# Row sums out of the product, an earlier split for the second head, and inverse roots on ScalarE in a two-layer transformer and state-space kernel

### What is the reference?

```python
x = _layernorm(x + _L0_attn_ref(x, ...))   # 16 heads of 16, causal
x = _layernorm(x + _L0_ffn_ref(x, ...))    # 16 heads of 128 with rotary, then a mixture of 4 experts
x = _layernorm(x + _L1_attn_ref(x, ...))   # state-space layer, 16 states
x = _layernorm(x + _L1_ffn_ref(x, ...))    # mixture of 8 experts
...
# _L0_attn_ref
scores = jnp.einsum('bhqd,bhkd->bhqk', q, k) * scale
scores = jnp.where(causal[None, None], scores, jnp.finfo(scores.dtype).min)
probs = jax.nn.softmax(scores, axis=-1)
attn = jnp.einsum('bhqk,bhkd->bhqd', probs, v)
attn = jnp.transpose(attn, (0, 2, 1, 3)).reshape(B, S, H)
return jnp.einsum('bsh,oh->bso', attn, w_o)
...
# _layernorm
return (x - m) / jnp.sqrt(v + eps)
```

### Which lines change?

First attention, groups 0 to 2: the padding columns of `val` are 1 instead of 0, so that the weighing product itself holds the row sums of the unscaled exponentials in its spare rows. ScalarE copies the product to `unscaled`; one matmul with `spread` brings each head's sum to that head's rows; ScalarE makes the inverse as exp(-ln x), and GpSimd multiplies. The exponentials of these groups no longer ask for an accumulator. Group 3 keeps the way of before. Queries, keys and the sums of the group before move to other steps: queries from 3 to 1, keys from 5 to 3, the sums' matmul from 2 to 5.

Second attention: head 1's high parts are made by ScalarE ahead of the loop, its low parts by VectorE after the first two maxima; the projection of head 3 moves to steps 0 and 2 of head 1.

Norms: all inverse roots are exp(-0.5 ln x) by ScalarE, in place, and no power by GpSimd; two loads of ScalarE's table are added for it in the later stages. The diff leaves out the same substitution at the other norms.

```diff
--- before.py
+++ after.py
...
@@ -151,15 +149,19 @@
                 else:
                     own.mark(ins)
 
-        def pool_rstd(pool, n, tiles):
-            pool.wait_ge(sem("var_ready"), n)
-            pool.tensor_tensor(rstd[:, tiles], var_eps[:, tiles], power[:, 0, tiles],
-                               ALU.pow).then_inc(sem("rstd_ready"), 1)
-
-        def pool_rstd_twice(pool, n, tiles):
-            pool.wait_ge(sem("var_twice"), 2 * n)
-            pool.tensor_tensor(twice[:, :, tiles], twice[:, :, tiles], power[:, :, tiles],
-                               ALU.pow).then_inc(sem("rstd_ready"), 1)
+        def root(act, x, n):
+
+            act.activation(x, x, ACT.Ln).then_inc(sem("rstd_log"), 1)
+            act.wait_ge(sem("rstd_log"), n)
+            act.activation(x, x, ACT.Exp, scale=-0.5).then_inc(sem("rstd_ready"), 1)
+
+        def act_rstd(act, n, of, tiles):
+            act.wait_ge(sem("var_ready"), n)
+            root(act, var_eps[:, tiles], of)
+
+        def act_rstd_twice(act, n, of, tiles):
+            act.wait_ge(sem("var_twice"), 2 * n)
+            root(act, twice[:, :, tiles], of)
 
 
         def keep_busy(pe, dst, n):
@@ -243,10 +245,11 @@
             pr = [sb(f"a_pr{i}", [P, S], ctx=lay) for i in range(3 * 2)]
             prT = [sb(f"a_prT{i}", [P, S], ctx=lay) for i in range(2 * A_G)]
             nmax = sb("a_nmax", [P, A_STEPS], ctx=lay)
-            ssum = sb("a_ssum", [P, A_STEPS], ctx=lay)
-            rsum = sb("a_rsum", [P, A_STEPS], ctx=lay)
+            ssum = sb("a_ssum", [P, A_GSTEPS], ctx=lay)
+            rsum = sb("a_rsum", [P, A_GSTEPS], ctx=lay)
             rwide = sb("a_rwide", [P, A_GSTEPS, A_ROWS], ctx=lay)
-            rT = sb("a_rT", [P, S], ctx=lay)
+            spread = sb("a_spread", [P, P], ctx=lay)
+            unscaled, inverse = sb("a_unscaled", [P, S], ctx=lay), sb("a_inverse", [P, S], ctx=lay)
             sc, tp, ob, xb = bank[0:4], bank[4:6], bank[6], bank[7]
             PAIRS_A = A_STEPS // 2
             A_GPAIRS = A_GSTEPS // 2
@@ -266,7 +269,7 @@
 
             def queries_turn(g):
 
-                return (0, 4)[g] if g < 2 else 3 * g + 1
+                return (0, 4)[g] if g < 2 else 3 * g
 
             def keys_turn(g):
                 return queries_turn(g) + 1
@@ -275,7 +278,7 @@
                 return 2 + n
 
             def sums_turn(g):
-                return 3 * g + 6 if g < A_GROUPS - 1 else 3 * g + 4
+                return 3 * g + 8 if g < A_GROUPS - 2 else g + 10
 
             with nc.Block() as blk:
                 @blk.sync
@@ -334,9 +337,15 @@
                                                 start=(kt == 0), stop=(kt == KD - 1))
                         ins.then_inc(sem("a_xb_in"), 1)
 
-                    def inverse_sums(g):
-                        pe.wait_ge(sem("a_rwide"), g + 1)
+                    def spread_sums(g):
+                        pe.wait_ge(sem("a_zeroed"), 6)
+                        pe.wait_ge(sem("a_unscaled"), g + 1)
                         pe.wait_ge(sem("a_xb_out"), sums_turn(g))
+                        pe.matmul(xb, spread[:, :], unscaled[:, :], start=True, stop=True).then_inc(sem("a_xb_in"), 1)
+
+                    def inverse_sums_last():
+                        pe.wait_ge(sem("a_rwide"), 1)
+                        pe.wait_ge(sem("a_xb_out"), sums_turn(A_GROUPS - 1))
                         for i in range(NT):
                             ins = pe.transpose(xb[:, i * P:(i + 1) * P],
                                                rwide[:, i * A_G:(i + 1) * A_G, :].rearrange("p h d -> p (h d)"), ident[:, :])
@@ -377,13 +386,14 @@
                         if e == 0:
                             pe.wait_ge(sem("a_xb_out"), values_turn(1) + 1)
                         if i == 0 and g:
-                            pe.wait_ge(sem("a_out"), g)
+                            pe.wait_ge(sem("a_unscaled"), g)
                         for j in range(i + 1):
                             for h in range(A_G):
                                 ins = pe.matmul(ob[rows(h), i * P:(i + 1) * P], val[:, j, A_G * g + h, :],
                                                 prT[(A_G * e + h) % (2 * A_G)][:, j * P:(j + 1) * P],
                                                 start=(j == 0), stop=(j == i))
-                        ins.then_inc(sem("a_weighed"), 1)
+                                if j == i:
+                                    ins.then_inc(sem("a_weighed"), 1)
 
                     def out_project_ready(t):
 
@@ -410,14 +420,14 @@
                             out_project_ready(0)
                         if u >= 4 and u % 2 == 0:
                             weigh((u - 4) // 2)
-                        if at == 2 and 0 < g < A_GROUPS:
-                            inverse_sums(g - 1)
+                        if at == 1 and g < A_GROUPS - 1:
+                            queries(g + 1)
                         if at == 3 and g < A_GROUPS - 1:
-                            queries(g + 1)
-                        if at == 5 and g < A_GROUPS - 1:
                             keys(g + 1)
+                        if at == 5 and 0 < g < A_GROUPS:
+                            spread_sums(g - 1)
                     out_project_ready(1)
-                    inverse_sums(A_GROUPS - 1)
+                    inverse_sums_last()
                     out_project_ready(2)
                     pe.wait_ge(sem("a_out"), A_GROUPS)
                     for t in range(NT):
@@ -452,11 +462,25 @@
                                                  ACT.Copy)
                         ins.then_inc(sem("a_xb_out"), 1)
 
-                    def take_sums(g):
+                    def take_unscaled(g):
+                        act.wait_ge(sem("a_weighed"), A_GSTEPS * (g + 1))
+                        if g:
+                            act.wait_ge(sem("a_out"), g)
+                        act.activation(unscaled[:, :], ob, ACT.Copy).then_inc(sem("a_unscaled"), 1)
+
+                    def invert(g):
+
                         act.wait_ge(sem("a_xb_in"), sums_turn(g) + 1)
                         if g:
                             act.wait_ge(sem("a_out"), g)
-                        act.activation(rT[:, :], xb, ACT.Copy).then_inc(sem("a_xb_out"), 1)
+                        act.activation(inverse[:, :], xb, ACT.Ln).then_inc(sem("a_xb_out"), 1)
+                        act.wait_ge(sem("a_xb_out"), sums_turn(g) + 1)
+                        act.activation(inverse[:, :], inverse[:, :], ACT.Exp, scale=-1.0).then_inc(sem("a_inverse"), 1)
+
+                    def take_sums_last():
+                        act.wait_ge(sem("a_xb_in"), sums_turn(A_GROUPS - 1) + 1)
+                        act.wait_ge(sem("a_out"), A_GROUPS - 1)
+                        act.activation(inverse[:, :], xb, ACT.Copy).then_inc(sem("a_inverse"), 1)
 
                     act.preload_act_table_set(EXP_LN)
                     act.wait_ge(sem("a_x"), 48)
...
@@ -480,13 +504,18 @@
                                 s = 2 * u + n
                                 if s >= 6:
                                     act.wait_ge(sem("a_turned"), s - 5)
+                                total = s - A_GSTEPS * (A_GROUPS - 1)
                                 act.activation(pr[s % 6][:, 0:w], sc_of(u, n)[:, 0:w], ACT.Exp, bias=nmax[:, s:s + 1],
-                                               scale=1.0, accum_out=ssum[:, s:s + 1]).then_inc(sem("a_exp"), 1)
+                                               scale=1.0,
+                                               accum_out=ssum[:, total:total + 1] if total >= 0 else None
+                                               ).then_inc(sem("a_exp"), 1)
+                        if at == 1 and g < A_GROUPS - 1:
+                            take_queries(g + 1)
                         if at == 2 and 0 < g < A_GROUPS:
-                            take_sums(g - 1)
-                        if at == 3 and g < A_GROUPS - 1:
-                            take_queries(g + 1)
-                    take_sums(A_GROUPS - 1)
+                            take_unscaled(g - 1)
+                        if at == 5 and 0 < g < A_GROUPS:
+                            invert(g - 1)
+                    take_sums_last()
 
 
                     for h in range(2):
@@ -495,6 +524,8 @@
                     act.wait_ge(sem("b_wv"), 16)
                     act.activation(wv_h[:, :, :], wv[:, :, :], ACT.Copy).then_inc(sem("b_wv_hi"), 1)
                     act.wait_ge(sem("a_late"), 144)
+                    for n in range(2):
+                        act_rstd_twice(act, n + 1, n + 1, half(n))
                     evac_act(act, 0, sem("a_turn2"), ln1w, ln1b)
 
                 @blk.vector
@@ -517,20 +548,17 @@
                                                scalar=halves[:, 0:1], in1=q_second[g % 2][:, :],
                                                op0=ALU.mult, op1=ALU.add).then_inc(sem("a_q"), 1)
 
-                    def widen(g):
```

(91 more changed lines are left out.)

### Where does the old version spend its time?

The page is one execution under the profiler, slowest core; times in us unless marked ns, Lnnn a source line. Parts: engine busy times, 40 slices in busy tenths (PEclk is TensorE's granted clock), DMA queues, the critical chain, the costliest instruction groups (busy, mean ns, idle before and its releaser), DMA issues. The chain is left out here.

```text
span 464.1 us, 7743 instructions; the slowest of 8 cores (457.7 to 464.1 us)
## 1 busy us (share of the span) xinstructions
PE 426.3 (92%) x2570; PEld 308.2 (66%) x2570; DVE 292.7 (63%) x765; ACT 297.7 (64%) x697; POOL 200.6 (43%) x189
## 2 busy tenths in 40 slices
PE   3989898898898999999999899999989898899996
PEld 1556556575676878788787787769765465655454
DVE  0475657647885866858677220457757889998422
ACT  1576675821568898998998753067436999994121
POOL 2000000032977777788687310113410799995000
PEclk9998898999998999999999999999999999999999
DMA  7900000013043212113100000060010297000000
GB/s 190 266 3 1 2 0 2 1 31 85 25 125 127 47 44 69 47 24 91 45 1 1 2 1 0 1 179 20 1 48 0 90 286 262 0 1 1 0 3 11
DMA packets 15916, 24.76 MB, mean 53 GB/s; under 512 B 4431, under 2 KB 8419, under 8 KB 15620
## 3 DMA queue, kind: packets, MB, share of 16 engines
q1 hardware_dynamic: 15876, 24.26, 18.3%
HBM read 24.11 MB, written 0.14 MB: 52 GB/s over the span
## 5 line engine op out<-in xcount | busy, mean ns | idle before, releaser
L920 DVE CUSTOM_DVE_ANT_0 psum<-psum,b_future 128x128 f32<-128x128 f32 (+1 forms) x64 | 32.0, 499 | 49.3 <-PE psum L704 48.2
L961 POOL TENSOR_TENSOR b_qk_l<-b_qk,b_qk_h 128x512 fp32r<-128x512 f32 x32 | 40.7, 1285 | 20.3 <-ACT b_qk_h L829 19.5
L898 DVE SCALAR_TENSOR_TENSOR b_part<-psum,b_bqk,b_rope 64x512 f32<-64x512 f32 x64 | 48.0, 750 | 2.3
L844 ACT ACTIVATE b_pr<-psum,b_nmax 128x128 f32<-128x128 f32 (+1 forms) x64 | 33.9, 530 | 19.8 <-DVE b_nmax L920 19.7
L1543 ACT ACTIVATE c_decays<-c_reach,c_nega 128x512 f32<-128x512 f32 x64 | 43.7, 714 | 1.7 <-DVE c_hs L1665 0.2
L953 POOL TENSOR_TENSOR b_qk<-b_part 128x512 f32<-128x512 f32 x32 | 41.0, 1293 | 8.2 <-DVE b_part L898 8.1
L1422 PEld LDWEIGHTS psum<-ident,c_scaled 128*128 128x128 f32 x256 | 27.4, 141 | 21.0 <-POOL c_scaled L1714 14.0
L543 DVE TENSOR_REDUCE a_nmax<-psum 128x2 f32<-128x256 f32 (+3 forms) x32 | 26.3, 822 | 21.6 <-PE psum L359 21.2
L1422 PE MATMUL psum<-ident,c_scaled 128*128 128x128 f32 x256 | 35.0, 279 | 4.9 <-POOL c_scaled L1714 2.5
L483 ACT ACTIVATE a_pr<-psum,a_nmax 128x128 f32<-128x128 f32 (+3 forms) x64 | 33.1, 524 | 5.9 <-DVE a_nmax L543 5.4
L849 ACT ACTIVATE b_pr<-b_pr,b_rsum 128x128 f32<-128x128 f32 (+1 forms) x64 | 35.8, 559 | 0.0
(11 more groups left out here) (256 smaller groups left out, 1138.1 us busy)
## 6 DMA issues: line engine op xcount, KB each, us to landing
b_wqk<-in_b_wqk SPq DMA_DIRECT2D x16, 256.0 KB, 3.1
d_up<-in_d_wup SPq DMA_DIRECT2D x8, 512.0 KB, 14.0
b_wv<-in_b_wv SPq DMA_DIRECT2D x8, 256.0 KB, 2.8
b_wo<-in_b_wo SPq DMA_DIRECT2D x1, 2048.0 KB, 12.2
d_dn<-in_d_wdn SPq DMA_DIRECT2D x8, 256.0 KB, 14.2
a_wqkv<-in_a_wqkv SPq DMA_DIRECT2D x4, 384.0 KB, 5.8
b_rope<-in_b_rope SPq DMA_DIRECT2D x1, 1024.0 KB, 8.7
m_up<-in_m_wup SPq DMA_DIRECT2D x4, 256.0 KB, 3.1
```

The lines of the kernel that those rows point to most:

```text
L844: act.activation(pr[s % (LAG + 1)][:, 0:w], sc[s % 2][:, 0:w], ACT.Exp, bias=nmax[:, s:s + 1], scale=-1.0, accum_out=ssum[:, s:s + 1]).the ...
L898: ins = v.scalar_tensor_tensor(out=t[lo:lo + half_p, 1, :], in0=xb_of(h, c)[hi:hi + half_p, :], scalar=bqk[lo:lo + half_p, c, 1, h:h + 1], ...
L920: v.tensor_tensor_reduce(out=x, in0=x, in1=future[:, S - w:S], scale=1.0, scalar=-LEAST, op0=ALU.add, op1=ALU.min, accum_out=nmax[:, s:s + ...
L961: pool.tensor_tensor(qk_l[h % 2][c][:, :], qk[c][:, :], qk_h[h % 2][c][:, :].bitcast(F32), ALU.subtract).then_inc(sem("b_qk_lo"), 1)
```

### How fast was the old version?

| | |
|---|---|
| time, median of 3 executions | 465.67 us (464.93 to 466.26) |
| profiled execution, its own time | 465.85 us |
| its span, slowest core (core 3) | 464.1 us |
| spans of the 8 cores | 457.7 to 464.1 us |
| busy: PE, PEld | 426.3 us (92%), 308.2 us (66%) |
| busy: DVE, ACT, POOL | 292.7 us (63%), 297.7 us (64%), 200.6 us (43%) |
| first attention, about | 0 to 100 us |
| second attention, about | 110 to 294 us |

### Did it help?

Change in run time: -1.0%.

The kernel after takes 460.62 us (459.60 to 461.77, 4 executions) against 465.67 us (464.93 to 466.26, 3 executions) for the kernel before in the same comparison; the ratio is 0.9896, 95% interval 0.9874 to 0.9918.

A forecast was written before the change was run, and what follows sets the result against it. The prediction took the ladder of dependent steps as the bound, though TensorE is nearly always busy on paper: 465.7 - 1.5 (first attention) - 1.5 (head 1) - 1.3 (roots) = 461.4, a little for the clock: 461.0 us, range 455.0 to 465.8.

The forecast's parts named there:

- First attention: First attention: VectorE loses a reciprocal, a widening and a product, keys move to narrower steps; 0.5 us a group, 1.5 in all.
- a ladder of waits: Both attentions: scores, maximum, exponential, transposes and weighing follow in order; a change counts only where it shortens one of these.
- ScalarE would gain little: First attention: 16 accumulator reads go, 1.4 us a group, against about 1.2 us more for three passes replacing one copy.
- The clock: First attention: falls to 1.2 GHz stay in the likeliest case; about one chance in three they go, for up to 5 us.
- The size given, 1.7 us for 3.4 us at 1.2 GHz: First attention, core 3: about 3.4 us at 1.2 GHz instead of 2.4 costs some 1.7 us.
- Head 1 of the second attention: Second attention: GpSimd makes head 1's low parts in 2.5 us behind a full queue; VectorE doing it earlier returns 1.5 us.
- Roots: Norms: two ScalarE passes need about 0.5 us against GpSimd's 1.03; two double and three single roots save about 1.3 us.
- The way to end slower: First attention: ScalarE's passes delay its next exponential, steps 2 and 5 grow 1 us, clock falls follow; about 468 us; slower 0.12.

### Why was the prediction right, and which of its steps were not?

The main cause of the measured outcome is that the slowest cores lose less time to falls of TensorE's clock from 2.4 to 1.2 GHz. From the kernel before to the kernel after the shortest core's span fell by 1.9 us in the mean over the executions (456.98 to 455.12), and the slowest core's by 4.8 us (463.65 to 458.88). The first attention, 16 heads worked in four groups of eight steps, is where most of that time was lost. Before, four of the eight profiled cores fall to 1.2 GHz near the end of each of three groups and take 20.44 us for a group instead of 18.89. In the three profiled kernels that have the old first attention, 14 of 24 core records show a fall between 40 and 80 us; in the three that have the new one, 0 of 24. The change of the first attention alone took 462.79 us against 465.66, with groups 1 and 2 no shorter at full clock; its slowest core fell by 2.7 us in the mean while its shortest grew by 0.7. And the old kernel with two dummy matmuls in each of steps 6 and 7, where TensorE had waited, took 463.41 against 465.36 us, without a fall there on any core, though groups 1 and 2 grew by 0.46 us.

- *The total.* 461.0 us was forecast and 460.62 measured, inside the range of 455.0 to 465.8, with the largest chance on faster. The sum behind it was not right in its parts, and that it met the time so closely is in part luck.
- *First attention, 0.5 us a group, 1.5 us in all, by shorter waits between VectorE and ScalarE.* This step failed. At full clock groups 1 and 2 take 18.89 us before and 18.91 after; group 0 gained 0.28 and the last 0.25 us, together 0.5. The step took a ladder of waits for the limit where TensorE, idle for only 1.2 of 18.89 us, was it. That ScalarE would gain little was right: it is busy for 13.8 us of group 1 before and 13.3 after.
- *The clock, left in place in the likeliest case, with one chance in three to go, for up to 5 us.* This step failed as well. The falls at 54 and 75 us went in all records; a longer one at 28 to 39 us came on six of the eight cores profiled after, and costs 2.3 us in group 0 and 1.3 in group 1, against three of 1.55 us before. The size given, 1.7 us for 3.4 us at 1.2 GHz, is close to the 1.55 us measured. The two misses offset one another: on the slowest cores of the two profiled executions this stage fell from 81.03 to 79.54 us, 1.5 us, of which 0.5 is work and 1.0 the clock.
- *Head 1 of the second attention, 1.5 us, by splitting its queries and keys earlier.* A little too much. With a fall of 3.4 us in that stretch on both sides, heads 0 to 3 take 37.31 us with this part and 38.61 without it, 1.3 us; on the four cores after where the fall lasts 6.8 us it is 0.7. The old kernel with this part alone took 464.40 against 465.66 us. The reason was half right. TensorE's wait for the low parts went from 1.78 to 0.83 us, but a wait of 2.58 us for VectorE's rotation came in, and against a core without a fall (37.67 us) only 0.4 us is left. The row taken for head 1's low parts (118.55 us) is head 0's; head 1's starts at 124.28 us and takes the same 2.51 us, but behind a wait of 0.69 us for ScalarE's high parts and not behind a full queue.
- *Roots, 1.3 us.* Measured 1.04 with the roots alone: 0.68 us at the first norm and 0.36 at the second. Two ScalarE passes of 0.21 us answer within 0.48 us, as forecast (0.5), where GpSimd took 1.19 us from VectorE's write to its own end. The mis-sized term is the three later norms, which gave nothing.
- *The way to end slower, 468 us: ScalarE's three passes stand in front of its next exponential, steps 2 and 5 grow by 1 us, and new falls follow.* It did not come. Steps 2 and 5 shrank, by 0.59 and 1.84 us; steps 1 and 3 grew, by 1.58 and 0.71 us, with the projections moved into them. New falls came only at 28 us and at 121 to 131 us. With only the order of the projections changed the kernel took 465.14 us, and with only the sums out of the product 466.40, both against 465.46, with falls still in every group of some cores: either part alone would have gained nothing.

The slowest core's 4.1 us in the profiled executions are thus: 0.65 us an earlier first maximum, which is not traced (on the eight cores before it lies anywhere between 17.2 and 18.6 us); 1.5 first attention; 0.7 and 0.4 the two roots' stretches; 0.95 the way from there through head 3; less 0.16 us from there to head 15. In this one pair the clock's share in the first attention, 1.0 us, is no larger than the roots' 1.1; that the clock is the larger part rests on the means over the executions.

The Trainium skill, "TensorE: Matmul & The Clock Gate", section "A second HAM failure mode: psum-queue depth-cycling", tells of a kernel of bf16 matmuls of 512 columns in which TensorE idles briefly and often between groups of matmuls and the clock swings between its two levels. This case's traces agree, with waits of 0.44 and 0.59 us within 2.3 us ahead of a fall, and no fall there in the run with these steps filled. What separates the 14 core records that fell from the 10 that did not, with the same instructions and the same waits, is not settled here; no run isolates it. On core 3 before, the falls begin 20.5 us apart and a group with a fall lasts 20.44 us, so each comes at the same place of its group. Nor is it isolated why the kernel after falls at 28 us: its group 0 keeps two waits of 0.71 and 0.25 us near one another, where groups 1 and 2 have 5 us between the long one and the next, and no fall begins there in 24 core records; but two of the eight cores have the same two waits and no fall.

### What carries over to other kernels?

Before counting what a change saves on an engine, compare two cores of the same execution. Here one was 6 us longer at a lower granted clock, and what a change did to TensorE's short waits counted for more on it than the work it saved. In a stage where such falls show, try separating short waits that are near one another, or filling them with matmuls that nobody reads, even at some added work: here that gained 2 us. And take the limit from TensorE's idle share of the stage, not from the length of the chain of waits: with 1.2 us idle of 18.9, lighter steps elsewhere brought nothing at full clock.

### What did the runs show that was not expected?

- Two halves of the first attention's change, the order of the projections and the sums out of the product, change nothing or cost a little alone (ratios 1.0011 and 1.0021) and gain 0.45% together. Each alone leaves or makes waits near one another (0.44 and 0.54 us in steps 6 and 7; 0.70 and 0.22 us in steps 4 and 5), and the pair does not in groups 1 and 2. That this is the reason is shown for steps 6 and 7, by the run that filled them, and argued for steps 4 and 5.
- Dummy work made the kernel faster: 12 matmuls of 128x512 in bf16 in the old kernel, ratio 0.9959 (0.9942 to 0.9977).
- The same 3.4 us at 1.2 GHz cost 1.55 us in a group of the first attention, 1.2 us at 143 us in the second attention and 0.9 us in head 1. In head 1 TensorE waits for others for part of the time; at 143 us it does not (on a core at full clock it is busy for the whole of that stretch), so its waits do not explain all of the difference. Core 2 of the kernel after spends 17.1 us at 1.2 GHz in its stages, and core 3 of the kernel before 13.7 us, and core 2 is 4.1 us shorter.
